# Down weights folded in two half-precision passes, and ScalarE's order changed in the pairs of chunks

### What is the reference?

```python
def ffn(x):                                   # x: rows of 256
    x = fwht(x * SU_ug) / 64                  # Walsh-Hadamard transform, normalised
    up   = x @ W_up.T   * (Wscale_ug[:1024] * 64)
    gate = x @ W_gate.T * (Wscale_ug[1024:] * 64)
    x = fwht(silu(gate) * up * SU_dp) / 64
    return x @ W_down.T * (Wscale_dp * 64)

x = x + 0.5 * ffn(layernorm(x))
x = x + einsum('bes,st->bet', layernorm(x), Wr + Wc) + bias   # decay matrices, upper triangular
x = x + 0.5 * ffn(layernorm(x))
```

### What was edited?

Each round's transposed down weights are scaled by `wsc` (2^13 over the norm) and split into an f16 high half by ScalarE and an f16 low half by VectorE; the fold is two f16 matmuls with an f16 `had`, in place of one f32 matmul. The scale is undone in `feta`. ScalarE makes the high half straight after the chunk's silu. VectorE's work of the first eleven chunks is written out in a new order: low halves of the folded operand ahead of the activations' low halves, the maximum over partitions and its broadcast one chunk earlier, the second group's statistics and split at other places, and the scaled copy (`wd_hi_down`) of rounds 2 and 3 on VectorE instead of ScalarE. In the pairs, ScalarE's copy of the up bank goes ahead of the silu of tile C22; the norms and units for the next two groups are put at other places of the pairs. `silx`, unused until the pairs, holds the f16 `had` and the scales.

```diff
+        hadh = silx[:, 0:P // 2].bitcast(F16)
+        wdc, wdi, wsc, fw = (silx[:, P + i:P + i + 1] for i in range(4))
...
@@ GpSimd
+            pool.wait_ge(had_ready, 1)
+            pool.tensor_scalar(hadh[:, :], had[:, :], 1.0, None, ALU.mult).then_inc(hadh_ready, 1)
...
                 if j == 1:
+                    pool.wait_ge(wdT_ready, 4)
                     combo_sums(pool, 0, UP)
...
@@ TensorE
             def wd_folds(r):
 
                 pe.wait_ge(wdT_ready, r + 1)
+                pe.wait_ge(hadh_ready, 1)
...
-                pe.matmul(HWD[r][:, :], had[:, :], wdT[:, r % 2, :], start=True, stop=True).then_inc(wd_fold, 1)
+                for h in (HI, LO):
+                    mm = pe.matmul(HWD[r][:, :], hadh[:, :], wdT_u[:, r % 2, h], start=(h == HI), stop=(h == LO))
+                mm.then_inc(wd_fold, 1)
...
+                if K == 4:
+                    mx_transpose()
                 if K == 5:
-                    mx_transpose()
-                if K == 6:
                     mx_broadcast()
...
@@ ScalarE
             def wdT_copy(r):
                 sc.wait_ge(wd_T, r + 1)
+                sc.wait_ge(wsc_ready, 1)
                 if r >= 2:
                     sc.wait_ge(wd_fold, r - 1)
-                sc.copy(wdT[:, r % 2, :], TWD[r][:, :]).then_inc(wdT_ready, 1)
+                sc.activation(wdT_u[:, r % 2, HI], TWD[r][:, :], ACT.Copy, scale=wsc[:, 0:1]).then_inc(wdT_hi, 1)
...
                 if 7 <= K < 10:
                     wd_hi(K - 7)
-                if 6 <= K < 10:
-                    wdT_copy(K - 6)
-                if 7 <= K < 11:
+                if 7 <= K < 9:
                     wd_hi_down(K - 7)
...
-                if (q, place) == (0, "copies_up"):
+                if (q, place) == (0, "end"):
                     sc.wait_ge(xl_ready, XU * i)
                     sc.wait_ge(s_ready, 4 * i)
-                norm = {(0, "copies_up"): (new_b, first), (1, "copies_gate"): (new_b, second),
+                norm = {(0, "end"): (new_b, first), (1, "copies_gate"): (new_b, second),
                         (1, "copies_up"): (new_a, first), (2, "copies_gate"): (new_a, second)}
-                units = {(2, "tile"): (A11, S1), (2, "copies_up"): (S2, A12), (3, "copies_gate"): (S3, S4),
-                         (3, "tile"): (A22,)}
+                units = {(2, "tile"): (A11,), (2, "copies_up"): (S1, S2), (3, "copies_gate"): (A12, S3),
+                         (3, "tile"): (S4,), (3, "copies_up"): (A22,)}
...
-            def copies(kind, v):
+            def bank_copy(kind, v):
 
                 bank = KINDS[kind]
                 sc.wait_ge(silu_ready if kind == GATE else a32_ready, KC + 4 * v)
                 sc.wait_ge(step1_done[kind], 2 * v + 1)
                 sc.copy(bank[1 - v % 2][:, :], bank[v % 2][:, :]).then_inc(copied[kind], 1)
+
+            def product_copy(kind, v):
...
+                if 6 <= K < 10:
+                    wdT_copy(K - 6)
...
                 gate_tile(v, C12)
+                bank_copy(UP, v)
                 gate_tile(v, C22)
-                copies(UP, v)
+                product_copy(UP, v)
                 prepare_next(v, "copies_up")
                 gate_tile(v, C21)
+                prepare_next(v, "end")
...
@@ VectorE
+            def wdT_lo(r):
+                dve.wait_ge(wdT_hi, r + 1)
+                dve.scalar_tensor_tensor(wdT_u[:, r % 2, LO], TWD[r][:, :], wsc[:, 0:1], wdT_u[:, r % 2, HI],
+                                         ALU.mult, ALU.subtract).then_inc(wdT_ready, 1)
+
+            def wd_hi_down(r):
+                dve.wait_ge(wdhi_ready, 2 * r + 2)
+                dve.tensor_scalar(wdn[:, r:NC:4, HI_DN, :], wdn[:, r:NC:4, HI, :], 1.0 / LO_UP, None, ALU.mult)\
+                   .then_inc(wd_dn_ready, 1)
...
-                chained(dve.tensor_scalar(fall[:, :], wdnorm[:, :], NORM_MIN, mxg[:, 0:1], ALU.max, ALU.mult))
-                chained(dve.tensor_scalar(fall[:, :], fall[:, :], TINY, None, ALU.max))
+                chained(dve.tensor_scalar(wdc[:, :], wdnorm[:, :], NORM_MIN, None, ALU.max))
+                chained(dve.reciprocal(wdi[:, :], wdc[:, :]),
+                        dve.tensor_scalar(fall[:, :], wdc[:, :], mxg[:, 0:1], TINY, ALU.mult, ALU.max))
+                dve.tensor_scalar(wsc[:, :], wdi[:, :], WDT_TOP, None, ALU.mult).then_inc(wsc_ready, 1)
...
-            for K in range(KC):
+            evict_up(0)
+            w_lo(1)
...
+            evict_up(3)
+            act_lo(2, 2)
+            dve.wait_ge(wd_sq, 2)
+            dve.tensor_reduce(mx[:, 1:2], wdss[:, :], AX_X, ALU.max).then_inc(mx_ready, 1)
+            w_lo(3)
+            mx_over_partitions()
+            evict_up(4)
+            mx_copy()
+            split_hi(1)
+            evict_up(5)
+            split_lo(1)
+            feta_scales()
+            act_lo(3, 3)
+            wdT_lo(0)
+            evict_up(6)
+            act_lo(4, 4)
+            act_lo(5, 5)
+            dve.wait_ge(feta_ready, 1)
+            for r in range(2):
+                evict_up(7 + r)
+                wdT_lo(1 + r)
+                act_lo(6 + r, 6 + r)
+                wd_lo(r)
+            evict_up(9)
+            wdT_lo(3)
+            wd_lo(2)
+            wd_hi_down(2)
+            act_lo(8, 8)
+            evict_up(10)
+            wd_lo(3)
+            wd_hi_down(3)
+            act_lo(9, 9)
+            for K in range(LAG, KC):
```

More of the change, by code:

```diff
@@ L37 @@
 NORM_MIN = 1e-18
+WDT_TOP = 2.0 ** 13
 XS = 2.0 ** 10
@@ L283, in macaron_kernel @@
         had_ready = sem("had_ready")
+        hadh_ready = sem("hadh_ready")
         ident_ready = sem("ident_ready")
@@ L307, in macaron_kernel @@
         wd_T = sem("wd_T")
+        wsc_ready = sem("wsc_ready")
+        wdT_hi = sem("wdT_hi")
         wdT_ready = sem("wdT_ready")
@@ L1070, in copies @@
                 sc.copy(bank[1 - v % 2][:, :], bank[v % 2][:, :]).then_inc(copied[kind], 1)
+            def product_copy(kind, v):
+                bank = KINDS[kind]
                 if v:
@@ L1143, in _ @@
             for v in range(NP):
-                copies(GATE, v)
+                bank_copy(GATE, v)
+                product_copy(GATE, v)
                 if v == 0:
@@ L1302, in _, with mx_over_partitions, mx_copy, feta_scales @@
             dve.tensor_reduce(mx[:, 0:1], fch[:, :], AX_X, ALU.max, apply_absolute_value=True).then_inc(mx_ready, 1)
-            def feta_scales():
+            def mx_over_partitions():
+                dve.wait_ge(mx_T, 1)
+                chained(dve.tensor_reduce(m2[:, :], T[0][0:2, 0:P], AX_X, ALU.max))
+                dve.tensor_scalar(m2d[:, :], ident[0:2, 0:2], m2[:, 0:1], None, ALU.mult).then_inc(m2d_ready, 1)
+            def mx_copy():
                 dve.wait_ge(mx_bcast, 1)
                 dve.tensor_copy(mxg[:, :], T[0][:, 0:2]).then_inc(mxg_ready, 1)
+            def feta_scales():
@@ L1311, in feta_scales @@
+                dve.tensor_scalar(wsc[:, :], wdi[:, :], WDT_TOP, None, ALU.mult).then_inc(wsc_ready, 1)
                 chained(dve.reciprocal(finv[:, :], fall[:, :]),
+                        dve.tensor_scalar(fw[:, :], wdc[:, :], F16_TOP / WD_TOP / WDT_TOP, None, ALU.mult),
                         dve.tensor_scalar(kdown[:, :], fall[:, :], 0.5 / 32.0 * WD_TOP / F16_TOP, None, ALU.mult))
-                dve.tensor_scalar(feta[:, :], fch[:, :], finv[:, 0:1], F16_TOP / WD_TOP, ALU.mult, ALU.mult)\
+                dve.tensor_scalar(feta[:, :], fch[:, :], finv[:, 0:1], fw[:, 0:1], ALU.mult, ALU.mult)\
@@ L1314, in feta_scales @@
                    .then_inc(feta_ready, 1)
[L1316 to L1335, removed]
@@ L1340, in evict_up @@
                 dve.wait_ge(silu_ready, K + 1)
+                if K >= NB:
+                    dve.wait_ge(alo_ready, K - NB + 1)
                 dve.scalar_tensor_tensor(a32[:, K % NB, :], UB[bank_of(K)][:, :], beta[:, c:c + 1], sil[:, K % NB, :],
@@ L1418, in mix_end @@
                    .then_inc(x_mix, 1)
-            for K in range(KC):
+            evict_up(0)
+            w_lo(1)
+            dve.wait_ge(wd_in[1], 16)
+            dve.tensor_scalar(wds[:, 1, 1], wds[:, 0, 1], cols[:, C_WSD.start + 1:C_WSD.start + 2], None,
+                              ALU.mult).then_inc(wd_scaled[1], 1)
+            dve.wait_ge(wd_scaled[1], 1)
+            wd_butterfly(dve, 0, 1, wd_bfl[1])
+            evict_up(1)
+            act_lo(0, 0)
+            dve.wait_ge(x_in[1], 16)
+            layer_stats(PREP, 1)
+            mean_var(PREP, 1)
+            evict_up(2)
+            act_lo(1, 1)
+            w_lo(2)
+            evict_up(3)
[31 more added lines that the diff above has]
+            for K in range(LAG, KC):
                 j, c = divmod(K, NC)
@@ L1436, in _ @@
                         x_unit_lo(dve, place_of(0, u))
-                if c == (3 if j == 1 else 1) and 1 <= j or K == 2:
+                if c == (3 if j == 1 else 1):
                     if j + 1 < NGRP:
@@ L1448, in _ @@
```

(4 more changed lines are left out.)

### What did one profiled run look like?

The page is one execution under the profiler, slowest core; times in us unless marked ns, Lnnn a source line. Parts: engine busy times, 40 slices in busy tenths (PEclk is TensorE's granted clock), DMA queues, the critical chain, the costliest instruction groups (busy, mean ns, idle before and its releaser), DMA issues.

```text
span 517.9 us, 8392 instructions
## 1 busy us (share of the span) xinstructions
PE 510.4 (99%) x3138; PEld 311.6 (60%) x3138; DVE 413.6 (80%) x724; ACT 275.1 (53%) x485; POOL 170.8 (33%) x186
## 2 busy tenths in 40 slices
PE   7999999999999999999999999999999999999997
PEld 6545565565565565565565566655456565656686
DVE  8987766997989899798998999997787757465652
ACT  4996666434445353544526456566856575454510
POOL 1887989414013130311505136034603350000000
PEclk9999999999999999999999999999999999999999
DMA  7902020201102010020201304210620163010012
GB/s 267 340 4 42 1 42 2 41 2 22 20 1 41 1 31 11 2 42 1 42 0 22 62 1 61 43 41 1 123 62 1 41 103 81 1 39 4 1 42 81
DMA packets 48208, 22.83 MB, mean 44 GB/s; under 512 B 41996, under 2 KB 44840, under 8 KB 48168
## 3 DMA queue, kind: packets, MB, share of 16 engines
q1 hardware_dynamic: 48168, 22.31, 17.9%
HBM read 7.88 MB, written 4.19 MB: 23 GB/s over the span
## 4 chain that ended last, share of the span: by engine, by line
PE 91%; DVE 6%; ACT 1%; issue 1%; POOL 0%; ACTq 0%; DVEq 0%; POOLq 0%
PE Dn L770 27%; PE U L755 14%; PE G L755 13%; PE T L755 12%; PE U L794 7%; PE G L794 7%; PE T L794 5%; PE G L663 1%; PE T L770 1%; PE Dn L787 1%; PE G L770 1%; PE Dn L697 1%; DVE a L1365 1%; DVE rmax L1193 1%; DVE wug L1206 1%
## 5 line engine op out<-in xcount | busy, mean ns | idle before, releaser
L770 PE MATMUL Dn<-wdn,act 128*128 128x256 f16 x1200 | 147.3, 273 | 0.2 <-DVE xs L1394 0.2
L1062 ACT ACTIVATE act<-a 128x512 f16<-128x512 f32 x110 | 69.0, 629 | 135.7 <-DVE a L1341 115.6
L770 PEld LDWEIGHTS Dn<-wdn,act 128*128 128x128 f16 x1200 | 117.4, 98 | 35.1 <-issue 0.7
L1346 DVE SCALAR_TENSOR_TENSOR act<-act,a 128x512 f16<-128x512 f16 x110 | 85.6, 784 | 0.0
L755 PE MATMUL G<-xT,wug 128*128 128x512 f16 x330 | 80.4, 379 | 0.2 <-DVE wug L1206 0.2
L755 PE MATMUL U<-xT,wug 128*128 128x512 f16 x330 | 80.2, 379 | 0.0
L500 POOL TENSOR_TENSOR nmean<-mv,mone 128x4 f32<-128x4 f32 x23 | 5.6, 242 | 193.7 <-DVE mv L1225 193.7
L755 PE MATMUL T<-xT,wug 128*128 128x512 f16 x276 | 63.3, 379 | 0.0
L1341 DVE SCALAR_TENSOR_TENSOR a<-U,beta,sil 128x512 f32<-128x512 f32 x57 | 42.4, 743 | 22.7 <-PE U L755 19.3
L755 PEld LDWEIGHTS U<-xT,wug 128*128 128x128 f16 x330 | 32.3, 98 | 38.9
L908 ACT ACTIVATE xn<-xs,nmr,rstd 128x256 f32<-128x256 f32 x90 | 47.1, 589 | 7.2 <-POOL nmr L506 6.3
(11 more groups left out here) (218 smaller groups left out, 775.4 us busy)
## 6 DMA issues: line engine op xcount, KB each, us to landing
xs<-in_L_attn_x_dram SPq DMA_DIRECT2D x7, 512.0 KB, 11.6
out_dram<-xs SPq DMA_DIRECT2D x14, 256.0 KB, 2.0
wn<-in_L_ffn_W_up_dram SPq DMA_DIRECT2D x4, 256.0 KB, 3.9
wn<-in_L_ffn_W_gate_dram SPq DMA_DIRECT2D x4, 256.0 KB, 4.1
wds<-in_L_ffn_W_down_dram SPq DMA_DIRECT2D x2, 512.0 KB, 7.1
xs<-in_L_attn_x_dram SPq DMA_DIRECT2D x2, 256.0 KB, 4.0
out_dram<-xs SPq DMA_DIRECT2D x4, 128.0 KB, 1.9
xT<-xhl SPq DMA_TRANSPOSE x19, 3.0
```

What stands on the lines that cost most here:

```text
L770: mm = pe.matmul(into[t // 2][:, (t % 2) * D:(t % 2 + 1) * D], acts[SLOT_OF[K]][:, a, t * P:(t + 1) * P], wdn[:, c, w, :], start=(c == 0 a ...
L1062: sc.activation(acts[SLOT_OF[K]][:, HI], a32[:, N % NB, :], ACT.Copy, scale=1.0 / LO_UP)\
L1346: dve.scalar_tensor_tensor(acts[SLOT_OF[K]][:, LO], acts[SLOT_OF[K]][:, HI], -LO_UP, a32[:, N % NB, :], ALU.mult, ALU.add).then_inc(alo_re ...
```

### How fast was the old version?

| | before |
|---|---|
| time, median of 3 runs | 520.14 us (519.98 to 520.57) |
| profiled execution: its time, its span | 519.69 us, 517.9 us |
| TensorE (PE) busy | 510.4 us, 99% |
| VectorE (DVE) busy | 413.6 us, 80% |
| ScalarE (ACT) busy | 275.1 us, 53% |
| GpSimd (POOL) busy | 170.8 us, 33% |
| granted TensorE clock | 1.00 in every stretch |
| chain that ended last | PE 91%, DVE 6%, ACT 1%, issue 1% |

### Did it help?

Slower: a run takes 0.96% more time than it did.

The change makes the kernel slower: 524.76 us (median of 4 runs, 524.70 to 525.44) against 520.06 us (519.60 to 520.57), ratio 1.0096, 95% interval 1.0084 to 1.0108. The profiled execution took 524.76 us, its span is 522.8 us (before: 519.69 and 517.9).

What follows compares the result with a forecast made beforehand. TensorE was taken to set the time almost everywhere, busy 99% of the span. From 520.1 us, 1.2 for the folds and 1.4 for the pairs came off, giving 517.5; predicted 517.6 us, range 516.3 to 519.3.

Steps and rivals of the forecast that it cites:

- TensorE's saving on a fold: Folds: two half-precision passes (0.43 us) replace a 0.86 us single-precision fold; four give back 1.7 us, likeliest 1.2 surviving.
- the slack ahead of the first down product: First down product starts at 59.81, its last inputs are done at 59.24 and 59.34: only 0.5 us of slack.
- ScalarE and VectorE fall behind: Rival: TensorE waits about 1 us at several folds and first down product, pairs gain nothing, 521.5 us; slower by over 0.2%: 0.05.
- The pairs: Moving a silu behind the up copy takes 0.7 us off each up wait; with units spread, expected gain 1.4 us.
- both 0.6 us waits: TensorE's waits for ScalarE's up bank copies in the pairs: 1.2 us in two places, each to shrink by 0.7.
- the gate wait: TensorE's 0.3 us wait in one place for ScalarE's gate bank copy; spreading the units can remove it.

### Why was the prediction wrong?

The forecast was 517.6 us (516.3 to 519.3), faster with a chance of 0.84. Measured were 524.76 us. (Its own sum, 520.1 - 1.2 - 1.4, gives 517.5.) Its parts, one by one:

**TensorE's saving on a fold was right, and it hardly arrived.** A single-precision fold holds TensorE 0.86 us, two half-precision passes 0.44 (they start at 45.65, the next gate product at 46.09), 1.7 us for four. But three folds wait for the low half of their operand, which VectorE now makes: 0.8, 0.4 and 0.3 us as recorded and some 0.17 us more each behind the modelled ends. Chunk 11 starts 0.18 us earlier, not 1.7. The forecast had let 0.7 to 1.7 us survive, likeliest 1.2.

**The step that failed was the slack ahead of the first down product.** The forecast saw only 0.5 us of slack there and named "ScalarE and VectorE fall behind" as the other side, with waits of about 1 us. But it priced VectorE's new low half at its undisturbed 0.7 us, gave the new order of VectorE's steps no price, and had no term for GpSimd's new wait. The main cause of the measured outcome is this: the change makes GpSimd's long sums wait for the last folded operand, so that they run from 56.7 to 60.9 us, right when VectorE does its last steps, and it puts the low half of chunk 8 ahead of what the down product waits for. While they and GpSimd's next steps run (to 63.8 us), GpSimd holds off VectorE's instructions whose tensors are all in SBUF. One low half takes 2.60 instead of 0.68 us, two scaled copies 0.85 and 1.13 instead of 0.28 us each, and the first down product starts at 64.08 us where TensorE was ready at 59.64. With the sums started after those steps, and nothing else altered, these three steps took 0.28, 0.68 and 0.28 us and the product started at 60.79 us (the kernel took 523.58 us, since the sums then held off later work and TensorE waited for a transpose at 79.99 us). With only the low half of chunk 8 put behind them the kernel took 520.57 us, with only the new wait of GpSimd taken out 520.52 us. Either mends 4.2 us, the clock's share (below) included; both together took 520.16 us, 4.6 us less than the change. So most of the cost comes from the two meeting. The Trainium skill, page "SBUF — State Buffer", section "Who interferes with whom", states that VectorE and GpSimd share a pair of SBUF ports as an exclusive lock. A VectorE instruction with two SBUF inputs contends for it with a GpSimd instruction that reads SBUF, one in a two-port mode contends with GpSimd too, and whoever issues first has the pair for the whole instruction while the other is blocked; a VectorE instruction with at most one SBUF input, outside those modes, does not contend. The trace agrees: the low half with two SBUF inputs, started at 58.88 us, ended at 61.48, after the sums had ended at 60.93, and the evictions and low halves that read PSUM kept their 0.74 and 0.86 us beside GpSimd's work.

**A price was missing: the clock.** After the 4.4 us wait the granted clock is 0.50, 1.2 GHz, until about 67.5 us (0.77 as the mean from 67 to 68), and the first down and gate products take 4.24 instead of 2.60 us. The forecast's worst case (521.5 us) had short waits only, and so fell short of the measured time. With 16 matmuls of no use put inside the wait the down product started just as late, the clock stayed at 1.00, and the kernel took 522.96 us, 1.8 us less. The Trainium skill, page "TensorE: Matmul & The Clock Gate", section "What's actually happening", says "the default state is throttled, and activity releases the throttle"; this case agrees, since activity alone, of no use, kept the clock.

**The pairs came out nearly as forecast, one part the other way.** Expected were 1.4 us; the change of the pairs put alone into the kernel before gave 518.70 against 519.99 us, 1.3 us. With the copy of the up bank ahead of a silu, both 0.6 us waits are gone. But the gate wait, which was to vanish, grew from 0.3 to 1.1 us: by the timeline, a norm of two tiles of rows (1.1 us on ScalarE), moved to the end of the first pair, stands in front of the next gate copy.

**The sum.** 4.44 us of waiting and 1.64 us of half clock, less 0.18 us from the folds and 1.0 us in the pairs, are the 4.9 us by which the span grew (517.9 to 522.8).

What stays open: whether the folding in two passes can gain at all here. With both faults mended (GpSimd's wait taken out, VectorE's low half put behind), the pairs still start 0.9 us later than with the pairs' change alone (327.4 against 326.5 us). The remaining waits (1.4 us at the folds, 1.0 us at the first down product, recorded) are for VectorE; no kernel that takes work off VectorE there, such as one with the two scaled copies back on ScalarE, was run.

### What carries over to other kernels?

A matmul made cheaper by splitting its operand moves work to the engines that feed it. Price the chain up to the next deadline with every instruction in it, and look at what GpSimd runs beside it: here a VectorE instruction that works from SBUF alone had to wait for the GpSimd instruction under way (0.68 us became 2.60), and one that reads PSUM did not (0.74 and 0.86 us as ever). So put the steps that release TensorE first and those that only free buffers behind them; and when a background job is moved, look where its own successors land, since the 3.3 us won at the first down product, and the clock's 1.6, were largely given back at a transpose 19 us later (4.0 us).

A wait of TensorE of several us can cost more than its length. Here 4.4 us cost 1.6 us more by the clock, and even dummy products in the gap saved 1.8 us.

### What was not expected of the hardware?

- The f16 scaled copy of 128 x 512 on VectorE takes 0.28 us undisturbed, and 0.77 to 1.13 us beside GpSimd's sums; the same copy on ScalarE takes 0.61 to 0.65 us beside GpSimd's work and 0.63 us with GpSimd idle.
- Not every wait lowers the clock: waits of 0.9 to 1.6 us at the first down product left it at 1.00, that of 4.3 us there was followed by 0.50 at once. With the sums held back, the 2.1 us before the gate product at 79.99 us were followed by 1.00 until 81 us and by 0.50 after it, in the profiled execution.
